# The set-up block joined to the loop of a fused graph network, and the first group's q and k as plain fp32 products

### Which function is being tuned?

```python
x = _layernorm(x + attention(x, W_qkv, adj))        # 4 heads of 32, masked softmax; x is (64, 128, 128)
x = _layernorm(x + graph_conv(x, W, adj, bias))     # diagonal, upper and lower part of adj, one weight each
x = _layernorm(x + mlp(A_hat @ x))                  # 128 -> 256 -> 128, batch norm over all 64*128 rows, twice
x = _layernorm(x + skip_lstm(gcn(x)))               # windows of 1 to 4 steps
# attention: qkv = x @ W;  softmax(q k^T / sqrt(32) + mask) @ v
# A_hat: (adj + I) scaled by 1/sqrt(degree) on both sides
```

### Which lines change?

The first block is gone: its parts stand at the head of each engine's stream in the second block. q and k of group 0 are one plain fp32 product each, so neither the input of group 0 nor the weights have to be split for them; VectorE takes their low halves from the bank. ScalarE's queue issues the load of the q, k and v weights, and for group 0 the four moves of k's high halves and the two of q's low halves; SyncE keeps the other six. The weights are split by ScalarE and VectorE. The turns before 5 and from 14 on are written out as lists, in the order that the loop gave (the turns between still loop), and the clock products are placed anew.

```diff
-        with nc.Block() as block:          # set-up block with its own end
...
+        def set_up_scalar(act):
+            act.dma_start(wqkv[:], io["wqkv"]).then_inc(wqkv_loaded, 16)
...
-        CLOCK_FIRST, CLOCK_FILL = 5, {0: 4}
-        CLOCK_GAPS = {(-1, "values", 0): (YB, 4), (0, "scores", 0): (S1, 6), (0, "transpose", 1): (YB, 8),
-                      (1, "transpose", 5): (YB, 6), (1, "transpose", 6): (YB, 6), (2, "scores", 8): (YB, 8)}
-        CLOCK_SUMS = 10
+        CLOCK_GAPS = {("anorm_t", 0): (YB, 30), ("queries", 1): (S1, 8), ("transpose", 1): (ZB, 6),
+                      ("scores", 4): (YB, 7), ("transpose", 5): (YB, 5), ("transpose", 6): (YB, 6),
+                      ("mix", 60): (S1, 8)}
...
+        FILL_PE = (
+            ("queries", 0), ("keys", 0), ("values", 0), ("anorm_t", 0), ("row_bias", 0), ("queries", 1),
+            ("scores", 0), ("scores", 1), ("keys", 1), ("scores", 2), ("transpose", 0), ("transpose", 1),
...
+        FILL_ACT = (
+            ("q_high", 0), ("k_high", 0), ("lay_keys", 0), ("lay_queries", 0), ("weights_high", 0), ("v_first", 0),
+            ("xt_high", 1), ("v_second", 0), ("q_high", 1), ("q_full", 1), ("exp", 0), ("k_high", 1),
...
+        FILL_DVE = (
+            ("q_low", 0), ("k_low", 0), ("weights_low", 0), ("mask", 0), ("degrees", 0), ("scale_adjacency", 0),
+            ("clear_keys", 0), ("v_left", 0), ("anorm_t", 0), ("row_bias", 0), ("max", 0), ("max", 1),
...
                         need(sp, q_hi_done, group + 1)
-                        lay_queries(par, 0)
-                        need(sp, k_hi_done, group + 1)
-                        lay_keys(par, both=False)
-                        need(sp, q_lo_done, group + 1)
-                        lay_queries(par, 1)
+                        lay_queries(sp, par, 0)
+                        if group:
+                            need(sp, k_hi_done, group + 1)
+                            lay_keys(sp, par, both=False)
+                            need(sp, q_lo_done, group + 1)
+                            lay_queries(sp, par, 1)
                         need(sp, k_lo_done, group + 1)
-                        lay_keys(par, both=True)
+                        lay_keys(sp, par, both=True)
...
                 def queries(group):
-                    need(pe, xt_lo_done, group + 1)
+                    if group == 0:
+                        pe.matmul(R0[:], wqkv[:, 0:D], xt_in[:, 0, :], start=True, stop=True).then_inc(q_mm, 1)
+                        return
+                    pe.wait_ge(qk_split, 2)
+                    need(pe, xt_lo_done, group)
+                    need(pe, q_hi_done, group)
                     need(pe, v_left, group)
...
+                    elif stage == "weights_high":
+                        act.wait_ge(wqkv_loaded, 16)
+                        act.copy(wqk_hi[:], wqkv[:, 0:2 * D]).then_inc(qk_split, 1)
+                    elif stage == "lay_keys":
+                        act.wait_ge(bufs_set, BUFS_SET)
+                        need(act, k_hi_done, 1)
+                        lay_keys(act, 0, both=False)
+                    elif stage == "lay_queries":
+                        need(act, q_lo_done, 1)
+                        lay_queries(act, 0, 1)
...
+                    elif stage == "weights_low":
+                        dve.wait_ge(qk_split, 1)
+                        dve.tensor_tensor(wqk_lo[:], wqkv[:, 0:2 * D], wqk_hi[:].bitcast(F32), ALU.subtract) \
+                           .then_inc(qk_split, 1)
```

More of the change, by code:

```diff
@@ L216, in build @@
         CLOCK_SETUP = 16
-        with nc.Block() as block:
[L218 to L274, removed]
@@ new lines, in set_up_sync, with set_up_gpsimd @@
+        def set_up_sync(sp):
+            sp.dma_start(xt_in[:, 0, :], io["xt"][:, 0:T]).then_inc(xt_ld[0], 16)
+            sp.dma_start(adjt[:], io["adjt"]).then_inc(adj_loaded, 16)
+            sp.dma_start(adj[:], io["adj"]).then_inc(adj_loaded, 16)
+            sp.dma_start(rows[:], io["rows"]).then_inc(rows_loaded, 16)
+        def set_up_gpsimd(pool):
+            pool.memset(idle_operand[:], 0.0).then_inc(idle_set, 1)
+            pool.memset(ident[:], 0.0).then_inc(pool_setup, 1)
+            pool.memset(ones_row[:], 1.0).then_inc(pool_setup, 1)
+            pool.memset(neg_half_wide[:], -0.5).then_inc(pool_setup, 1)
+            pool.memset(eps_wide[:], EPS).then_inc(pool_setup, 1)
+            pool.memset(zero_wide[:], 0.0).then_inc(pool_setup, 1)
+            pool.wait_ge(pool_setup, 5)
+            pool.affine_select(out=ident[:], in_=ident[:], compare_op=ALU.not_equal, fill=1.0, base=0,
+                               pattern=[[-1, N]], channel_multiplier=1).then_inc(pool_setup, 1)
+            pool.memset(k_head[:, 0, 1].rearrange("p b h n -> p (b h n)").bitcast(F32), 0.0).then_inc(bufs_set, 1)
@@ new lines, in split_adjacency @@
+        def split_adjacency(pool):
+            pool.wait_ge(adj_loaded, 32)
+            pool.affine_select(out=adj_split_t[:, 0, :], in_=adjt[:], compare_op=ALU.is_equal, fill=0.0,
+                               base=0, pattern=[[-1, N]], channel_multiplier=1).then_inc(pool_setup, 1)
+            pool.affine_select(out=adj_split_t[:, 1, :], in_=adjt[:], compare_op=ALU.is_gt, fill=0.0,
+                               base=0, pattern=[[-1, N]], channel_multiplier=1).then_inc(pool_setup, 1)
+            pool.affine_select(out=adj_split_t[:, 2, :], in_=adjt[:], compare_op=ALU.is_gt, fill=0.0,
+                               base=0, pattern=[[1, N]], channel_multiplier=-1).then_inc(pool_setup, 1)
@@ new lines, in set_up_vector, with set_up_tensor @@
+        def set_up_vector(dve):
+            dve.memset(k_head[:, 0, 0].rearrange("p b h n -> p (b h n)").bitcast(F32), 0.0).then_inc(bufs_set, 1)
+            for part in range(V_PARTS):
+                for par in range(2):
+                    dve.memset(v_heads(par, part)[:, :, HD:VW], 1.0 if part == 0 else 0.0).then_inc(bufs_set, 1)
+        def set_up_tensor(pe):
+            pe.wait_ge(idle_set, 1)
+            keep_clock(pe, bank[0], CLOCK_SETUP)
+        def set_up_scalar(act):
+            act.dma_start(wqkv[:], io["wqkv"]).then_inc(wqkv_loaded, 16)
@@ L387, in build @@
             ("first_sum", -1), ("xt_low", 2), ("x1_biased", -2), ("x1_rstd", -1), ("x1_apply", -1))
[L389 to L401, removed]
+        FILLED, DRAINED = 5, G - 2
@@ new lines, in build @@
+        FILL_PE = (
+            ("queries", 0), ("keys", 0), ("values", 0), ("anorm_t", 0), ("row_bias", 0), ("queries", 1),
+            ("scores", 0), ("scores", 1), ("keys", 1), ("scores", 2), ("transpose", 0), ("transpose", 1),
+            ("scores", 3), ("values", 1), ("attend", 0), ("transpose", 2), ("attend", 1), ("queries", 2),
+            ("scores", 4), ("transpose", 3), ("attend", 2), ("scores", 5), ("keys", 2), ("scores", 6),
+            ("transpose", 4), ("attend", 3), ("transpose", 5), ("scores", 7), ("values", 2), ("attend", 4),
+            ("transpose", 6), ("attend", 5), ("queries", 3), ("scores", 8), ("transpose", 7), ("attend", 6),
+            ("scores", 9), ("aggregate", 0), ("keys", 3), ("scores", 10), ("transpose", 8), ("attend", 7),
+            ("aggregate", 1), ("mix", 0), ("transpose", 9), ("scores", 11), ("mix", 1), ("aggregate", 2),
+            ("values", 3), ("attend", 8), ("mix", 2), ("transpose", 10), ("attend", 9), ("aggregate", 3),
+            ("queries", 4), ("scores", 12), ("transpose", 11), ("mix", 3), ("attend", 10), ("scores", 13),
+            ("aggregate", 4), ("keys", 4), ("scores", 14), ("transpose", 12), ("attend", 11), ("aggregate", 5),
+            ("mix", 4), ("transpose", 13), ("scores", 15), ("mix", 5), ("aggregate", 6), ("values", 4),
+            ("attend", 12), ("mix", 6), ("neighbours", 0), ("transpose", 14), ("attend", 13), ("aggregate", 7),
+            ("queries", 5), ("scores", 16), ("transpose", 15), ("mix", 7), ("attend", 14), ("scores", 17),
+            ("aggregate", 8), ("keys", 5), ("scores", 18), ("transpose", 16), ("attend", 15), ("aggregate", 9),
+            ("hidden", 0), ("mix", 8), ("transpose", 17), ("scores", 19), ("mix", 9), ("aggregate", 10),
+            ("values", 5), ("attend", 16), ("mix", 10), ("neighbours", 1), ("transpose", 18), ("attend", 17))
@@ new lines, in build @@
+        FILL_POOL = (
+            ("split_adjacency", 0), ("degree_power", 0), ("xt_low", 1), ("v_third", 0), ("q_low", 1), ("k_low", 1),
+            ("xt_low", 2), ("late_split", 0), ("v_third", 1), ("q_low", 2), ("k_low", 2), ("first_sum", 0),
+            ("xt_low", 3), ("x1_rstd", 0), ("x1_apply", 0), ("x1_low_0", 0), ("x1_low_1", 0), ("v_third", 2),
+            ("q_low", 3), ("k_low", 3), ("first_sum", 1), ("xt_low", 4), ("x1_biased", 0), ("x1_rstd", 1),
[5 rows of a table added]
+        DRAIN_PE = (
+            ("aggregate", 47), ("queries", 15), ("scores", 56), ("transpose", 55), ("mix", 47), ("attend", 54),
```

(250 more changed lines are left out.)

376 lines of the change are left out of this document (101 added, 275 removed), and 20 rows, old and new, of tables (DRAIN_ACT, DRAIN_DVE, DRAIN_POOL, FILL_POOL).

### What did one profiled run look like?

The page is one execution under the profiler, slowest core; times in us unless marked ns, Lnnn a source line. Parts: engine busy times, 40 slices in busy tenths (PEclk is TensorE's granted clock), DMA queues, the critical chain, the costliest instruction groups (busy, mean ns, idle before and its releaser), DMA issues. The chain is left out here.

```text
span 393.6 us, 10441 instructions; the slowest of 8 cores (386.7 to 393.6 us)
## 1 busy us (share of the span) xinstructions
PE 366.8 (93%) x3370; PEld 312.2 (79%) x3370; DVE 268.5 (68%) x1343; ACT 316.9 (80%) x790; POOL 230.3 (59%) x350
## 2 busy tenths in 40 slices
PE   8699995999999999999999999989868997999993
PEld 3367795999999999999999999978743445868992
DVE  4547663687887887787787978965464445547755
ACT  2468883899999999999999999984658963478772
POOL 4636884798988989889889888679410003000002
PEclk9999996999999999999999999999999999999999
DMA  2695744445536446355365355100005000000001
GB/s 76 151 219 115 174 100 98 103 109 142 126 97 155 105 114 162 81 137 122 89 159 118 92 128 118 46 2 2 2 2 213 0 1 2 0 2 0 2 0 54
DMA packets 38280, 33.60 MB, mean 85 GB/s; under 512 B 4177, under 2 KB 29650, under 8 KB 38098
## 3 DMA queue, kind: packets, MB, share of 16 engines
q1 hardware_dynamic: 38226, 32.94, 33.8%
HBM read 11.43 MB, written 0.52 MB: 30 GB/s over the span
## 5 line engine op out<-in xcount | busy, mean ns | idle before, releaser
L729 ACT ACTIVATE work_a<-work_a 128x128 f32<-128x128 f32 x256 | 88.3, 503 | 3.6 <-DVE work_a L919 3.6
L919 DVE CUSTOM_DVE_ANT_0 work_a<-bank,mask 128x128 f32<-128x128 f32 x256 | 58.8, 285 | 36.7 <-PE bank L512 19.4
L503 PE MATMUL bank<-w_l,work_a 128*128 128x128 f32 x384 | 55.4, 282 | 0.9 <-ACT work_a L690 0.9
L503 PEld LDWEIGHTS bank<-w_l,work_a 128*128 128x128 f32 x384 | 49.8, 193 | 3.4 <-ACT work_a L690 2.1
L684 ACT ACTIVATE probs_hi<-bank 128x512 f16<-128x512 f32 x64 | 44.6, 697 | 8.3 <-PE bank L512 8.3
L571 PE MATMUL bank<-k_head,q_pairs 128*128 128x256 f32 x256 | 44.9, 298 | 6.4 <-issue 4.6
L855 DVE SCALAR_TENSOR_TENSOR probs_lo<-bank,probs_hi 128x512 f16<-128x512 f32 x64 | 43.2, 675 | 7.1 <-ACT probs_hi L684 7.1
L571 PEld LDWEIGHTS bank<-k_head,q_pairs 128*128 128x128 f32 x256 | 37.4, 193 | 10.2 <-issue 7.7
L690 ACT COPY work_a<-bank 128x384 f32<-128x384 f32 x64 | 37.1, 582 | 9.5 <-PE bank L476 9.4
L524 PEld LDWEIGHTS bank<-v_parts,probs_hi 128*128 128x128 f16 x768 | 38.3, 96 | 2.5 <-DVE probs_lo L855 1.3
L512 PE MATMUL bank<-ident,work_a 128*128 128x128 f32 x256 | 39.1, 276 | 1.1 <-DVE probs_lo L855 0.6
(11 more groups left out here) (180 smaller groups left out, 1000.2 us busy)
## 6 DMA issues: line engine op xcount, KB each, us to landing
q_pairs<-q_parts SPq DMA_DIRECT2D x64, 128.0 KB, 2.3
k_head<-k_parts SPq DMA_DIRECT2D x64, 128.0 KB, 2.6
work_a<-in_xt SPq DMA_DIRECT2D x16, 256.0 KB, 3.1
k_head<-k_parts SPq DMA_DIRECT2D x64, 64.0 KB, 2.1
work_a<-in_x SPq DMA_DIRECT2D x16, 256.0 KB, 3.0
lstm_w<-in_lstm_w SPq DMA_DIRECT2D x1, 2048.0 KB, 7.6
out<-fin SPq DMA_DIRECT2D x2, 256.0 KB, 2.0
wqkv<-in_wqkv SPq DMA_DIRECT2D x1, 192.0 KB, 3.5
```

The lines of the kernel that those rows point to most:

```text
L503: mm = pe.matmul(z_bank(y)[:, b * D:(b + 1) * D], agg3[:, b % 2, k * N:(k + 1) * N], w_l1[:, k, :], start=(k == 0), stop=(k == 2))
L729: e = act.activation(scores[:, b % 2, cols], scores[:, b % 2, cols], ACT.Exp, bias=neg_max[:, b % 2, h:h + 1], scale=-1.0)
L919: op = dve.tensor_tensor_reduce(scores[:, b % 2, cols], (S0, S1)[b % 2][:, cols], mask[:], -1.0, 3.0e38, ALU.add, ALU.min, neg_max[:, b % ...
```

### How long did it take before?

| | |
|---|---|
| time, median of 3 runs | 392.12 us (391.61 to 392.68) |
| time of the profiled execution | 395.35 us |
| its span, slowest core (5) | 393.6 us |
| spans of the 8 cores | 386.7 to 393.6 us |
| busy TensorE, VectorE, ScalarE, GpSimd | 93%, 68%, 80%, 59% |

### What happened to the run time?

Slower: a run takes 1.1% more time than it did.

The changed kernel took 396.14 us (median of 4 runs, 394.73 to 398.22) against 391.87 us for the kernel before: ratio 1.0111, 95% interval 1.0056 to 1.0166, so slower, by 1.1%. Executions in which a die ran at a lower granted clock from about 297 us on are left out of all comparisons of times; the traces of the two kernels with one list turned are of such executions, so they are read only up to the scores of batch 16, which lie before that.

What follows compares the result with a forecast made beforehand. In the fill nothing runs full, and a later start of group 0 is mostly passed on to the end. 392.1 + 3.4 (later scores) - 1.0 (earlier loads) = 394.5; predicted 394.4 us, range 391.4 to 396.8.

Steps and rivals of the forecast that it cites:

- ScalarE's issue of moves holds its stream: Fill, group 0: ScalarE's six moves take about 4.0 us, until 14.7, before its weights copy; if hardly holding, 390.4 us.
- The length of the chain: Fill, VectorE: mask to remainder of v, 7.5 us before, some 0.7 waiting; remainder ends near 22.5, scores 0 about 23.2.
- The 38 clock products ahead of the first scores: Fill, TensorE: 30 and 8 clock products take 9 us and alone hold scores 0 until about 21 us.
- About 1 us given back: Group 0 to 1: SyncE's bulk loads come some 4 us earlier, out of the way of group 1's moves, about 1 us.
- Both terms of the sum: Whole kernel: 3.4 us lost by later first scores, 1.0 us given back by earlier bulk loads.

Runs made afterwards that it cites:

- VectorE's list turned: Changed kernel with VectorE's mask, degrees, scaling and clearing of keys ahead of the low half of the weights; 391.7 us, 1.0002 times the kernel before.
- ScalarE's list was turned: Changed kernel with ScalarE's copy of the high half of the weights ahead of its six moves; first scores at 20.3 us, no comparable time.

### Why was the prediction right, and which term was off?

**The cause.** The prediction was 394.4 us (391.4 to 396.8) and slower; the kernel took 396.14 us, and 394.95 us in a second measurement. VectorE's list has the low half of the weights ahead of mask, degrees, clearing of keys and the remainder of v. That low half waits for a copy that ScalarE makes only after issuing six moves, so the chain starts at 15.06 us, the remainder of v ends at 24.12 us, and the scores of batch 0, which the change meant to bring forward, start at 25.03 us instead of 19.81. With the low half of the weights put behind the clearing of keys in that list, and nothing else altered, the first scores came at 20.4 us (median of the cores) and the kernel took 1.0002 times the time before (0.9970 to 1.0033); the changed kernel on the same chip took 1.0099 times (1.0053 to 1.0146). The loss of 1% is this order.

**ScalarE's issue of moves holds its stream: it does.** The prediction had six moves take 4.0 us, from 10.7 to 14.7 us. They took 4.33 (10.25 to 14.58), and ScalarE computed nothing meanwhile; that the end came out almost exactly is two small errors cancelling. With the copy of the weights put ahead of the moves, the chain started at 10.40 us (core 5) and the first scores at 20.3 (median). The Trainium skill, "DMA: Bandwidth & Descriptors", section "Issuing engines are not separate DMA queues", says that starting DMAs from several engines only saves time on the sequencer, usually little beside the DMA itself. The first half agrees: with the copy ahead in both kernels, the moves were issued until 14.17 us by two engines and until 16.55 by SyncE alone, and the first scores came at 20.3 and 20.5 us. As for the second, one of ScalarE's moves took 0.66 us (keys) or 0.82 us (queries) to issue and 2.9 or 4.6 us (medians) until it landed; it is the six in a row that held the copy for 4.33 us.

**The length of the chain: the term that was off.** The prediction took 7.5 us from mask to the end of the remainder of v in the kernel before, less 0.7 of waiting, and so had the remainder end near 22.5 (15.5 and 6.8 make 22.3) and the scores start at 23.2. The chain took 8.7 us (15.41 to 24.12), 1.9 more than the 6.8 allowed. Its waits stayed as long as before, 0.69 us for GpSimd's power of the degrees and 0.80 before the clearing, so nothing was to be taken off. And the scaling of the adjacency took 1.28 us, beside an operation of GpSimd, instead of the 0.28 of the kernel before (core 5):

```profile
10.59 0.28 DVE L832 TENSOR_SCALAR anorm<-anorm,degs 128x128 f32<-128x128 f32 x1 [0.70 <-POOL degs L998]
```

So the first scores came 5.2 us late instead of 3.4.

**The 38 clock products ahead of the first scores, said to hold TensorE until about 21: not what came last.** On core 7, 30 products took 6.64 us and eight took 3.33, the latter after 1.57 us of standing still and at half the clock (1.90 where the clock stayed up); they were over by 23.8, the remainder of v at 24.1. With all 38 left out the first scores stayed late, at 25.5 us against 24.9 (medians), and the granted clock of that stretch fell to 0.56.

**About 1 us given back, as SyncE's bulk loads get out of the way of group 1's moves: of the right size, the reason only argued.** From the first scores of group 0 to those of group 1 the median core took 12.4 us instead of 13.7. In the kernel before (core 5) group 1's first moves follow right behind the bulk loads, 2.95 us after the first scores; in the changed kernel (core 7) the loads are long issued, and the moves follow 0.88 us after the first scores:

```profile
22.23 0.43 SPq L464 DMA_DIRECT2D lstm_b<-in_lstm_b  x1
22.76 1.14 SPq L415 DMA_DIRECT2D q_pairs<-q_parts  x2
```

```profile
18.97 0.43 SPq L580 DMA_DIRECT2D lstm_b<-in_lstm_b  x1
25.91 1.40 SPq L515 DMA_DIRECT2D q_pairs<-q_parts  x2
```

No run changed this alone. From group 4's first scores to the end nothing changed (313 us). So of 5.3 us at the first scores 3.3 are left at group 4 (79.0 against 75.7) and 3.5 in the span of the median core (392.9 against 389.4). The time of the slowest core rose by 4.3 (391.87 to 396.14) in the first measurement and by 3.4 (391.6 to 394.95) in the second, against the 2.3 that was forecast. Both terms of the sum were too small, 3.4 for 5.3 us lost and 1.0 for 1.8 given back, and that they partly cancel helped the time into the range.

**Open.** With the weights put behind the clearing in VectorE's list, the clock products come last and 1.4 us lie between the remainder of v and the queries of group 1; leaving out some of them as well was not tried. With the rest as it is, at most 0.8 us could come of it, since these queries also need GpSimd's low half of the input, which ends 0.84 us before them on every core. With that list the median core reaches group 4 at 73.5 us, 2.2 us ahead of the kernel before, and in the executions compared its span is 387.1 us against 388.1, and yet the time of the slowest core is the same; in most traces, of the kernel before too, single cores lose 2 to 7 us in groups 1 to 3, standing still ahead of scores, and why was not pursued.

### What carries over to other kernels?

When a wait is removed, look at the next one in every engine's list: an operation that now depends on another engine's later work belongs behind all work that doesn't, as the 7 us of VectorE's work here. A DMA issued from a computing engine costs that engine's stream its issue time, here 0.7 us each, so put copies that others wait for ahead of it. Clock products in front of a late operation show as a busy engine; leave them out once, and the wait under them shows.

### What was not expected of the hardware?

VectorE's scaling of a 128x128 tile took 1.28 us where GpSimd's 1.26 us subtraction had started 0.06 us before it, and 0.28 or 0.29 us where GpSimd was idle (the kernel before, and the kernels with VectorE's or ScalarE's list turned); with all moves on SyncE the two met again (13.08 and 13.14 us), and it took 1.28. So it was on all eight cores of each trace. The Trainium skill, "SBUF — State Buffer", section "Who interferes with whom", says that some VectorE instructions and GpSimd's share a port that whoever issues first holds for its whole instruction. The trace fits that, as the scaling ended 0.08 us after the subtraction (19.30 and 19.22); that it was the port, no run shows.

The subtraction itself took 3.23 us (15.88 to 19.11, core 7) in the kernel with VectorE's list turned, where it started during the clearing of keys with a two-input VectorE operation next, the low half of the weights. It took 1.27 us during the same clearing (15.39 us, core 5) where ScalarE's list was turned and that operation was already done, so the clearing alone does not hold it. On all eight cores of both traces with VectorE's list turned it ended 1.12 or 1.13 us after VectorE's operation had ended (17.98 on core 7), though at 1.27 us it would there have been over by 17.15, before that operation began at 17.62. So it waited for an operation that had not yet begun; by what means, no run shows.
